# A ViT block on eight cores: the calls of five engines in a new order, and new PSUM banks for their uses

## The edit

The operations and their operands in SBUF are the same. The order of the calls is another one on SyncE (the DMA queue), TensorE, ScalarE, VectorE and GpSimd, and so are nearly all bank numbers, with the waits that guard a bank's reuse. Two things beside the order are new: the first `embed_high` waits for each half of the high weights itself, so that x may be rounded before the weights, and GpSimd's `low_global` is two calls where it was one. The lists are long; shown are the beginnings of the five, TensorE's calls where tiles 11 and 12 of the feed-forward part stand after the change, and those of before around tile 11's. After the change the products `up` of tiles 14 to 24 follow the last `scores_t`; before it those of tiles 11 to 24 did.

```diff
@@ -384,115 +384,115 @@
                 n = tile_rows(t)
                 sp.dma_start(o_dram[t * P:t * P + n, :], res[0:n, t % 2, :]).then_inc(S[f"out{t % 2}"], 16)
 
-            load_tok(0)
-            load_tok(1)
             load_x(0)
             load_x(1)
             load_x(2)
+            load_tok(0)
+            load_tok(1)
+            load_proj()
+            load_x(3)
             load_bias_tok()
-            load_x(3)
             load_x(4)
+            load_weight(0)
+            load_weight(1)
             load_qkv()
+            load_comp()
+            key_ones()
             load_x(5)
             load_x(6)
-            load_comp()
             load_x(7)
+            spread_part(0, True)
+            spread_part(1, True)
+            spread_part(0, False)
+            spread_part(1, False)
             load_x(8)
-            load_weight(0)
-            load_weight(1)
+            load_weight(2)
             load_x(9)
             load_x(10)
-            spread_part(0, True)
-            spread_part(1, True)
             load_x(11)
-            spread_part(0, False)
-            spread_part(1, False)
-            spread_global(0, 0, True)
+            spread_part(2, True)
+            spread_part(3, True)
+            spread_part(2, False)
...
@@ -541,6 +541,8 @@
                 n = tile_rows(t)
                 o = bank[b][0:n, 0:E]
                 for k in range(KP):
+                    if t == 0 and k % (KP // 2) == 0:
+                        pe.wait_ge(S["w_hi_ready"], 1 + k // (KP // 2))
                     mm(o, x_hi[:, t % XB, k, 0:n], w_hi[:, k, :], start=(k == 0), stop=False)
                     if t == 0 and k % (KP // 2) == 0:
                         pe.wait_ge(S["w_lo_ready"], 1 + k // (KP // 2))
@@ -787,977 +789,1067 @@
             embed_high(0, 0)
             embed_high(1, 1)
             embed_low(0, 0)
+            embed_low(1, 1)
             embed_high(2, 2)
-            embed_low(1, 1)
-            embed_high(3, 3)
             embed_low(2, 2)
-            embed_low(3, 3)
-            turn_ln1(0, 4)
+            setup(3)
+            embed_high(3, 4)
+            embed_low(3, 4)
             embed_high(4, 5)
+            turn_ln1(0, 6)
             embed_low(4, 5)
-            embed_high(5, 6)
-            embed_low(5, 6)
             turn_ln1(1, 7)
-            turn_ln1(2, 0)
+            pe.wait_ge(S["bo_ready"], 1)
+            turn_ln1(2, 3)
+            turn_ln1(3, 0)
+            weight_total(0, 1)
+            turn_ln1(4, 2)
+            project_v(0, 4)
+            project_qk(0, 6)
+            weight_total(1, 5)
+            project_qk(1, 7)
+            compress(0, 3)
+            embed_high(5, 0)
+            embed_low(5, 0)
+            pe.wait_ge(S["scaled"], 1)
             embed_high(6, 1)
+            pe.wait_ge(S["ln1t_ready"], 5)
+            embed_high(7, 2)
             embed_low(6, 1)
-            pe.wait_ge(S["ln1t_ready"], 3)
-            turn_ln1(3, 0)
-            embed_high(7, 2)
-            project_qk(0, 0)
+            embed_low(7, 2)
+            pe.wait_ge(S["v_ready"], 1)
+            turn_ln1(5, 4)
+            pe.wait_ge(S["rest_ready"], 1)
+            score(0, 0, 6)
+            pe.wait_ge(S["scaled"], 4)
+            score(0, 1, 5)
+            score(0, 2, 7)
+            pe.wait_ge(S["cg_ready"], 1)
+            score(0, 3, 3)
+            score(0, 4, 0)
             pe.wait_ge(S["h_ready"], 7)
-            turn_ln1(4, 1)
-            compress(0, 3)
-            pe.wait_ge(S["rest_ready"], 1)
-            project_qk(1, 0)
-            pe.wait_ge(S["ln1t_ready"], 5)
-            turn_ln1(5, 1)
-            embed_low(7, 2)
-            project_v(0, 4)
+            score(0, 5, 1)
+            pe.wait_ge(S["h_ready"], 8)
+            turn_ln1(6, 2)
             pe.wait_ge(S["ln1t_ready"], 6)
-            turn_ln1(6, 1)
-            pe.wait_ge(S["h_ready"], 8)
-            embed_high(8, 2)
-            pe.wait_ge(S["rest_ready"], 2)
-            project_qk(2, 0)
-            compress(1, 1)
-            embed_low(8, 2)
+            embed_high(8, 4)
+            pe.wait_ge(S["s_read"], 1)
+            project_qk(2, 6)
+            pe.wait_ge(S["s_read"], 2)
+            project_qk(3, 5)
+            embed_low(8, 4)
+            pe.wait_ge(S["s_read"], 3)
+            compress(1, 7)
+            turn_shifts(0, 2)
+            weight_total(2, 3)
+            embed_high(9, 0)
             project_global(0, 1)
-            embed_high(9, 3)
+            pe.wait_ge(S["rest_ready"], 3)
+            embed_high(10, 6)
+            embed_low(9, 0)
+            pe.wait_ge(S["h_ready"], 9)
             project_v(1, 4)
-            embed_low(9, 3)
+            project_global_values(0, 7)
+            pe.wait_ge(S["rest_ready"], 4)
+            embed_high(11, 5)
+            embed_low(10, 6)
+            pe.wait_ge(S["scaled"], 7)
+            scores_t(0, 0, 3)
+            embed_low(11, 5)
+            embed_high(12, 2)
             pe.wait_ge(S["grest_ready"], 2)
-            weight_total(0, 1)
-            pe.wait_ge(S["h_ready"], 9)
-            embed_high(10, 2)
-            pe.wait_ge(S["scaled"], 1)
-            score(0, 0, 1)
+            scores_t(0, 1, 1)
             pe.wait_ge(S["h_ready"], 10)
-            project_qk(3, 3)
-            pe.wait_ge(S["rest_ready"], 3)
-            score(0, 1, 0)
-            pe.wait_ge(S["s_read"], 1)
-            score(0, 2, 1)
-            weight_total(1, 5)
-            embed_low(10, 2)
-            pe.wait_ge(S["s_read"], 2)
-            score(0, 3, 0)
+            scores_t(0, 2, 0)
             pe.wait_ge(S["v_ready"], 2)
-            score(0, 4, 4)
-            pe.wait_ge(S["s_read"], 3)
-            embed_high(11, 1)
-            pe.wait_ge(S["s_read"], 4)
-            score(0, 5, 0)
-            pe.wait_ge(S["rest_ready"], 4)
-            score(1, 0, 3)
-            pe.wait_ge(S["s_read"], 5)
-            score(1, 1, 4)
-            pe.wait_ge(S["s_read"], 6)
-            score(2, 0, 0)
+            scores_t(0, 3, 4)
+            pe.wait_ge(S["gv_ready"], 1)
+            embed_high(13, 7)
             pe.wait_ge(S["h_ready"], 11)
-            score(2, 1, 2)
+            scores_t(0, 4, 6)
+            pe.wait_ge(S["h_ready"], 12)
+            scores_t(0, 5, 5)
+            embed_low(12, 2)
+            pe.wait_ge(S["exp_ready"], 1)
+            turn_ln1(7, 3)
+            pe.wait_ge(S["exp_ready"], 2)
+            weigh(0, 0, 1)
+            turn_ln1(8, 0)
+            weigh(0, 1, 1)
+            score(1, 0, 4)
+            turn_ln1(9, 6)
+            score(1, 1, 5)
...
+            pe.wait_ge(S["sg_ready"], 21)
+            pe.wait_ge(S["prod_ready"], 21)
+            up(11, 0, 0, 5)
+            pe.wait_ge(S["h_ready"], 23)
+            scores_t(10, 2, 2)
+            pe.wait_ge(S["sg_ready"], 22)
+            pe.wait_ge(S["prod_ready"], 22)
+            up(11, 1, 4, 1)
+            pe.wait_ge(S["ptt_ready"], 10)
+            score(11, 0, 3)
...
-            scores_t(17, 1, 4)
-            pe.wait_ge(S["pr_ready"], 18)
-            score(19, 4, 5)
+            up(12, 0, 4, 7)
+            pe.wait_ge(S["ot_ready"], 17)
+            scores_t(17, 5, 3)
             pe.wait_ge(S["s_read"], 100)
-            scores_t(17, 2, 6)
-            pe.wait_ge(S["exp_ready"], 95)
-            score(19, 5, 0)
-            turn_shifts(18, 7)
-            pe.wait_ge(S["exp_ready"], 96)
-            weigh(16, 0, 4)
-            weigh(16, 1, 4)
-            pe.wait_ge(S["ot_ready"], 16)
-            scores_t(17, 3, 2)
+            turn_shifts(18, 6)
             pe.wait_ge(S["s_read"], 101)
-            turn_out(15, 3)
+            turn_out(15, 2)
+            pe.wait_ge(S["exp_ready"], 98)
+            turn_out(16, 1)
             pe.wait_ge(S["s_read"], 102)
-            scores_t(17, 4, 1)
-            turn_out(16, 4)
-            pe.wait_ge(S["exp_ready"], 98)
-            scores_t(17, 5, 2)
-            weigh(17, 0, 1)
-            weigh(17, 1, 1)
+            pe.wait_ge(S["exp_ready"], 99)
+            up(12, 1, 0, 5)
+            pe.wait_ge(S["sh_read"], 19)
+            pe.wait_ge(S["exp_ready"], 100)
+            up(13, 0, 6, 3)
+            pe.wait_ge(S["ao_ready"], 16)
+            score(19, 4, 2)
+            pe.wait_ge(S["sg_ready"], 25)
...
+            turn_prod(13, 3)
             weigh(18, 1, 0)
-            pe.wait_ge(S["exp_ready"], 107)
-            scores_t(19, 4, 1)
-            pe.wait_ge(S["exp_ready"], 108)
-            scores_t(19, 5, 3)
+            pe.wait_ge(S["exp_ready"], 109)
             pe.wait_ge(S["exp_ready"], 110)
-            up(11, 0, 2, 4)
-            turn_out(18, 0)
+            up(14, 1, 6, 7)
+            pe.wait_ge(S["exp_ready"], 111)
+            turn_z(15, 5)
             pe.wait_ge(S["exp_ready"], 112)
-            up(11, 1, 1, 3)
-            up(12, 0, 5, 6)
-            turn_heads(18, 0)
-            turn_z(13, 1)
-            pe.wait_ge(S["prod_ready"], 23)
```

(323 more changed lines are left out.)

2888 lines of the change are left out of this document (1376 added, 1512 removed).

## The program it belongs to

```python
# x: (128, 3, 224, 224) f32; 196 patches of 768 values per image, width 256
h = patchify(x) @ W_tok.T + b_tok
y = layernorm(h)
# local branch: first 128 columns, 8 heads of 16, causal attention over 196 tokens
lq, lk, lv = split(y[..., :128] @ w_lqkv + b_lqkv, 3)
local = causal_attn(lq, lk, lv) @ w_lproj + b_lproj
# global branch: 4 tokens compressed to 1 (49 per image), 8 heads of 16
c = (y.reshape(B, 49, 4 * 256) @ w_comp + b_comp)[..., 128:]
gq, gk, gv = split(c @ w_gqkv + b_gqkv, 3)
glob = repeat(causal_attn(gq, gk, gv) @ w_gproj + b_gproj, 4, axis=1)
g = softmax(concat([local, glob]) @ w_gate + b_gate)      # 2 weights per token
h = h + concat([g[..., :1] * local, g[..., 1:] * glob])
# feed-forward, inner width 1024; activations rounded to 8 bits per row, weights to -1, 0, 1 times a scale
z = act_quant(layernorm(h))
u = silu(z @ wq(w_gate_ffn).T) * (z @ wq(w_up).T)
out = h + act_quant(u) @ wq(w_down).T
```

## Where the time went without the edit

| | before |
|---|---|
| median of 3 runs | 379.46 us (379.45 to 382.25) |
| span of the profiled core (core 4) | 377.3 us |
| spans of the 8 cores | 367.7 to 377.3 us |
| mean granted TensorE clock of core 4 | 0.968 |
| TensorE matmuls busy | 334.3 us, 89% |
| VectorE busy | 286.2 us, 76% |
| ScalarE busy | 239.3 us, 63% |
| GpSimd busy | 161.1 us, 43% |
| longest idle stretch of TensorE by one releaser | 9.3 us, ahead of its first matmul |

### Profiler output for the unedited kernel

How to read it: one execution, slowest core, us unless ns; L and a number is a source line. 1 busy time by engine, 2 the same in 40 slices (tenths; PEclk the granted TensorE clock), 3 DMA queues, 4 the chain that set the end, 5 groups by cost and what they waited for, 6 DMA issues and landing times. The chain is left out here.

```text
span 377.3 us, 9806 instructions; the slowest of 8 cores (367.7 to 377.3 us)
## 1 busy us (share of the span) xinstructions
PE 334.3 (89%) x3448; PEld 262.7 (70%) x3448; DVE 286.2 (76%) x805; ACT 239.3 (63%) x504; POOL 161.1 (43%) x345
## 2 busy tenths in 40 slices
PE   0999989689998999999999899999799998878773
PEld 0999868558876576877886688888587855434452
DVE  3474758819689999888899386546779899999993
ACT  4266412541665888989776477537255799898772
POOL 7078859526226232446557545563320210022222
PEclk9999989968999999999999899999899999989999
DMA  8569963432422320213605540052430000000011
GB/s 191 163 207 318 186 162 85 103 117 67 113 62 68 67 86 3 78 51 91 142 13 136 129 78 17 3 121 57 113 68 4 4 3 0 14 31 30 14 57 50
DMA packets 31427, 31.15 MB, mean 83 GB/s; under 512 B 11170, under 2 KB 27538, under 8 KB 30994
## 3 DMA queue, kind: packets, MB, share of 16 engines
q1 hardware_dynamic: 31378, 30.52, 32.4%
HBM read 15.02 MB, written 3.21 MB: 48 GB/s over the span
## 5 line engine op out<-in xcount | busy, mean ns | idle before, releaser
L2532 DVE TENSOR_REDUCE nmax<-bank 68x2 f32<-68x392 f32 (+2 forms) x104 | 59.3, 591 | 26.2 <-PE bank L641 13.8
L1876 ACT ACTIVATE pt<-bank 128x392 f32<-128x392 f32 (+2 forms) x112 | 48.9, 470 | 33.2 <-PE bank L683 21.6
L767 PE MATMUL bank<-w_up,zt 128*128 128x512 bf16 (+1 forms) x200 | 50.5, 386 | 4.6 <-ACT res L1961 1.8
L544 PE MATMUL bank<-w_hi,x_hi 128*128 128x256 f32 (+1 forms) x150 | 41.8, 311 | 9.5 <-ACT x_hi L1788 9.5
L3270 POOL TENSOR_TENSOR res<-res,h 128x256 f32<-128x256 f32 (+1 forms) x25 | 18.2, 730 | 63.1 <-ACT res L1961 63.1
L547 PE MATMUL bank<-w_lo,x_hi 128*128 128x256 f32 (+1 forms) x150 | 39.6, 297 | 0.0
L1942 ACT ACTIVATE sg<-bank,au 128x512 f32<-128x512 f32 (+1 forms) x50 | 34.0, 690 | 8.7 <-PE bank L767 7.3
L544 PEld LDWEIGHTS bank<-w_hi,x_hi 128*128 128x128 f32 (+1 forms) x150 | 30.3, 202 | 10.4 <-ACT x_hi L1788 9.9
L3191 POOL TENSOR_TENSOR ve<-mv,eps 128x1 f32<-128x1 f32 (+2 forms) x34 | 7.3, 215 | 68.8 <-DVE mv L2615 46.5
L767 PEld LDWEIGHTS bank<-w_up,zt 128*128 128x128 bf16 (+1 forms) x200 | 17.8, 99 | 24.0 <-issue 3.9
L2405 DVE TENSOR_TENSOR prod<-bank,sg 128x512 f32<-128x512 f32 (+1 forms) x50 | 33.1, 681 | 1.1 <-ACT sg L1942 1.0
(11 more groups left out here) (174 smaller groups left out, 922.9 us busy)
## 6 DMA issues: line engine op xcount, KB each, us to landing
xt<-in_x SPq DMA_DIRECT2D x24, 384.0 KB, 4.5
qs<-part SPq DMA_DIRECT2D x48, 98.0 KB, 3.4
ks<-part SPq DMA_DIRECT2D x48, 98.0 KB, 3.4
out<-res SPq DMA_DIRECT2D x24, 128.0 KB, 1.7
gqs<-gpart SPq DMA_DIRECT2D x24, 49.0 KB, 2.5
gks<-gpart SPq DMA_DIRECT2D x24, 49.0 KB, 2.4
prod<-in_ffn_gate SPq DMA_DIRECT2D x1, 1024.0 KB, 9.4
pr_room<-in_ffn_up SPq DMA_DIRECT2D x1, 1024.0 KB, 10.7
```

What stands on the lines that cost most here:

```text
L544: mm(o, x_hi[:, t % XB, k, 0:n], w_hi[:, k, :], start=(k == 0), stop=False)
L767: m = mm(bank[b][0:n, :], zt[:, t % 2, k, 0:n], w_up[:, k, c:c + HALF], start=(k == 0), stop=(k == 1))
L1876: act.activation(dst, src, ACT.Exp, scale=HD ** -0.5).then_inc(S["exp_ready"], 1)
L2532: dve.tensor_reduce(o, i, AX_X, ALU.max, negate=True).then_inc(S["s_read"], 1)
```

## Timing with the edit

Run time went down by 0.9%.

| | before | after |
|---|---|---|
| median time | 379.75 us (13 runs) | 377.15 us (13 runs) |
| ratio to before | | 0.991, 95% interval 0.9883 to 0.9936 |
| span of the profiled core | 377.3 us (core 4) | 373.3 us (core 1) |
| mean span of the 8 cores | 372.7 us | 370.5 us |

The account below looks back on a forecast made before the run. TensorE was taken to bound the kernel's middle, but not the start, 40 to 120 us or 320 to 378 us. From 379.5 us, 3.8 (tail) and 3 (first third) were subtracted: 373 us, with 8 chances in 10 for 362 to 383.

Parts of the forecast that it names:

- The tail: After the last transposed scores: three feed-forward tiles done earlier take about 10 us off; TensorE pays 6.2 us for them sooner.
- the net term: Tail gain less TensorE's earlier payment for the up products of three tiles: 3.8 us gained.
- The first third: From 40 to 120 us, earlier embedding and clipping and six score banks return a third of TensorE's 9.2 us idle, 3 us.
- The start as before: First matmul needs 1.57 MB landed at some 190 GB/s, 8.3 us, plus a copy: unchanged.
- The other side: Earlier work delays VectorE's maxima, opening TensorE's middle some 0.5 us in each of 20 slots: 386 us; slower by over 1%: 0.21.

## Looking back

### Why the prediction was right in direction and range, and missed the size

The forecast was 373 us, within 362 to 383, with a gain of more than 1% at 0.55 and a time within 1% at 0.24. Measured are 377.15 us, a ratio of 0.991 (0.9883 to 0.9936) where the forecast meant 0.982. So the direction and the range held, and the likeliest of its three outcomes did not come.

**The cause of the outcome.** Two changes of the order gain, each of which was put back alone, and other parts of it give some back. The tail is shorter. With only the end put back (from the transposed scores of attention slot 14 on, so that feed-forward tiles 12 and 13 follow the last scores again) the kernel went from 374.67 to 382.34 us, 7.2 us by the ratios. In the mean of the 8 cores the time from the last transposed scores to the end was then 74.2 us instead of 66.5, and those scores ended at the same time within 0.2 us. And what stands ahead of the tail ends sooner. With VectorE's sums and clipping of the feed-forward weights put back at their old, later places (with the third weight's load and three small totals on TensorE moved to fit) it went from 374.67 to 384.24 us, 10 us by the ratios. Here the tail keeps its length, 66.6 us, and the last scores end 9.4 us later. Both are differences against the new order with the same reduced waits. They don't add up to the whole, since each part leans on the rest. What the new order gives back is 3.1 us by its first loads and 1.8 us by redundant waits, both told below, and an amount not isolated between 120 and 200 us.

**The tail, forecast as 10 us shorter, of which TensorE pays 6.2 us.** The mechanism held, and the first of the two sizes: the time from the last transposed scores to the end fell by 8.6 us in the mean of the 8 cores (7.9 us on the profiled ones, 73.5 to 65.6). The payment was sized wrong. With two of the three tiles put back behind the scores TensorE's last scores came no sooner (303.3 us against 303.1), where two thirds of 6.2 us would be 4.1; with the new end behind the old order they came 2.9 us later. So the net term, 3.8 us for three tiles, was too small behind the new order, where two tiles are worth 7.2 us (5.3 to 9.0); behind the old order the new end gained 3.4 us (1.5 to 5.3), as forecast. The tiles' work went into time that was idle: between 260 and 320 us TensorE is busy 58.1 us and VectorE 55.5 us in the mean with the new end, 54.6 and 48.3 us with the old one.

**The first third, forecast as 3 us given back.** TensorE's largest wait there is gone: between 40 and 120 us it waited 2.0 to 6.3 us for moved row maxima before, and 0.4 us at the most after. From 60 to 120 us TensorE is busy 59.10 us at a clock of 1.00, where it was 52.98 us at 0.91. But no time had been gained by 120 us: in the first 60 us TensorE is busy 41.03 us instead of 48.33. In the mean of the 8 cores it had been busy 100.4 us by 120 us, before 102.4 us, at mean granted clocks of 0.97 and 0.98. Only a part of that loss has a known cause: with the weights loaded first it is 2.3 us smaller, with late clipping 1.6 us; the other 3 us were not isolated. The early clipping is a good trade all the same, as putting it back shows: 1.6 us more of TensorE's work in the first 60 us and 4.9 us less in the next, again in the mean of the cores.

**"The start as before": the step that failed first.** The forecast worked out the bytes that must land before the first matmul of the new kernel, 1.57 MB in four pieces, and took the start as unchanged. It did not do the same for the old one: two halves of the weights and one tile of x, three pieces of 0.393 MB, 1.18 MB. The first matmul moved from 9.27 to 10.57 us on the profiled cores, and from 9.0 to 10.8 us in the mean of the 8. With the loads and splits of the embedding weights alone put ahead of x again the kernel took 373.01 us, ratio 0.9828 to before: the new load order costs 3.1 us (1.3 to 5.0 us by the interval). TensorE could do nothing with the x tiles that came first until the weights were there.

**The waits, of which the forecast had nothing.** The new text has 479 waits ahead of TensorE's calls, the old one 389. Taking 45 of them out, all implied by others, brought 377.15 to 374.67 us, 1.8 us by ratio (0.2 to 3.5); adding 51 to the old order, and two in its first embedding, cost 1.6 us (0.3 to 2.9). That is an estimate of 30 to 40 ns for each, worked out from these two, with intervals from near zero to some 80 ns. With the waits of both orders written by one rule the new order stands at 0.9862 / 1.0043 = 0.982 (0.977 to 0.987) of the old, 6.8 us faster, the size of the forecast. That is luck in part: it holds the 3.1 us lost in the start, so the gains of the end and of the earlier weight work were taken too small, and two errors met.

**The other side, 386 us by maxima that come late.** The stretch from 120 to 200 us did open, by 3.2 us in the mean of the 8 cores (74.20 us of TensorE's work against 79.15 on the profiled ones), about a third of the 10 us of this rival. The clipping was not the reason, as with late clipping the stretch is as open, 75.1 us in the mean. Nor are the maxima seen there: TensorE's longest waits in it on the profiled core, after the change, are

```profile
PE bank L640 <- DMA ks<-part: 1.8, 1, 1.8
PE bank L769 <- issue: 1.6, 1, 1.6
PE bank L786 <- DVE ptt L2777: 1.0, 1, 1.0
```

for operands that the DMA queue moves, for nothing that the profile shows, and for a transposed product. VectorE is fuller there, 75.6 us of 80 in the mean against 70.8 before. What opens the stretch was not isolated. Nor is what the new banks are worth by themselves: no run changed banks without an order.

### What to carry to other kernels

Where a tail is bound by one engine, look at how much of that engine's work is left when the tail begins, and put whole pieces of it ahead, into stretches in which both engines still idle (here two tiles moved ahead were worth 7.2 us). Do one-off work before the main engine's chain needs the same helper, even where this holds up the main engine for a while (putting the preparation of three weights back late cost 10 us). Load first what the first operation needs, and nothing in front of it. Count the waits of a new order as a part of the change, and compare orders with waits written by the same rule. And look at all cores: the slowest core before had its last scores end 5.9 us behind the mean of the 8, so that a pair of slowest cores shows a smaller delay than there was.

### What the runs showed of the hardware that was not expected

The first matmuls of an execution run at half rate while the granted clock column reads 1.00. Before, core 4, a matmul of 256 columns starts every 0.21 us from 9.65 to 14.60 us, a group of six follows, and from 15.61 us on one starts every 0.12 us:

```profile
9.65 0.41 PE L547 MATMUL bank<-w_lo,x_hi 128*128 128x256 f32 x1
9.87 0.41 PE L544 MATMUL bank<-w_hi,x_hi 128*128 128x256 f32 x1
...
15.61 0.28 PE L544 MATMUL bank<-w_hi,x_hi 128*128 128x256 f32 x1
15.73 0.28 PE L547 MATMUL bank<-w_lo,x_hi 128*128 128x256 f32 x1
```

256 columns in 0.21 us are 1.2 GHz; 256 in 0.12 us are some 2.1 to 2.2 GHz. In the new kernel, whose first matmul is at 10.57 us, single matmuls stand 0.21 us apart up to 16.87 us and 0.12 us apart from 18.70 us on, with the change inside the group of twelve between. There too the column has 1.00 from 0 to 20 us. The Trainium skill has the two rates (TensorE: Matmul & The Clock Gate, "What's actually happening"): cold at 1.2 GHz, warm at 2.4 GHz. The first spacing agrees with the lower, the second comes near the higher; the column does not show the step.

A redundant wait seems not to be free for TensorE: 45 fewer gained 1.8 us (0.2 to 3.5) and 51 to 53 more cost 1.6 us (0.3 to 2.9), some 30 to 40 ns each. Both intervals come close to zero, and where this time goes in the execution is not shown.
